# GATv2 node stage: gain and bias taken from ScalarE's copy into the weights and a bias matmul

**Profiler page.** How to read it: one execution, slowest core, us unless ns; L and a number is a source line. 1 busy time by engine, 2 the same in 40 slices (tenths; PEclk the granted TensorE clock), 3 DMA queues, 4 the chain that set the end, 5 groups by cost and what they waited for, 6 DMA issues and landing times. The chain is left out here.

```text
span 5390.3 us, 98111 instructions
## 1 busy us (share of the span) xinstructions
PE 3477.2 (65%) x20963; PEld 2435.6 (45%) x20964; DVE 3337.2 (62%) x13733; ACT 2244.1 (42%) x6490; POOL 3612.9 (67%) x4923
## 2 busy tenths in 40 slices
PE   4527699777788499969789999520009995100398
PEld 3417688676756244422267676420007774100133
DVE  6534488444488477778678888633508886153388
ACT  0005477676767244423278888400004441000155
POOL 2747577776645477727678888675755556757698
PEclk8659999999999799979899999755559996555699
DMA  1005489898889541101134444341129895311498
GB/s 30 1 21 158 148 275 278 237 261 245 249 267 285 190 130 52 53 15 38 36 125 149 143 149 143 116 125 35 41 80 290 290 291 157 87 32 41 153 342 299
DMA packets 550296, 816.07 MB, mean 151 GB/s; under 512 B 118278, under 2 KB 266957, under 8 KB 549794
## 3 DMA queue, kind: packets, MB, share of 16 engines
q1 hardware_dynamic: 396148, 559.30, 33.3%
q0 software_dynamic: 69184, 122.90, 9.3%
q10 hardware_dynamic: 84816, 132.30, 6.5%
HBM read 493.29 MB, written 329.46 MB: 153 GB/s over the span
## 5 line engine op out<-in xcount | busy, mean ns | idle before, releaser
L620 POOL DMA_INDIRECT agg_dst<-e_rows,e_put_i x392 | 390.7, 997 | 203.9 <-issue 118.8
L1868 POOL DMA_INDIRECT e_rows<-h,e_other_i x392 | 389.6, 994 | 150.8 <-issue 118.8
L1209 POOL TENSOR_TENSOR n_rstd<-n_rstd,minus_half 128x4 f32<-128x4 f32 x294 | 333.9, 1136 | 23.1
L689 POOL DMA_INDIRECT agg<-e_msg,e_put_i x196 | 195.2, 996 | 164.7 <-DVEq L718 113.4
L1222 ACT ACTIVATE n_o<-n_y_ps,n_shift,n_rstd 128x128 f32<-128x128 f32 x784 | 294.3, 459 | 13.1 <-POOL n_shift L1489 12.5
L364 POOL DMA_INDIRECT by_src<-s_pay_s,s_place_i x196 | 188.2, 960 | 111.0 <-issue 58.8
L2353 POOL TENSOR_TENSOR n_u<-n_u 128x512 f32<-128x512 f32 x98 | 124.6, 1271 | 205.3 <-DVE n_u L2300 205.3
L895 POOL DMA_INDIRECT x_rows<-x,d_other_i x196 | 185.9, 948 | 112.2 <-issue 58.5
L1690 POOL DMA_INDIRECT lg_rows<-x,e_other_i x196 | 186.2, 950 | 110.0 <-issue 59.4
L2154 PE MATMUL n_y_ps<-n_w,n_gt 128*128 128x128 f32 x1568 | 239.6, 275 | 0.0
L895 POOL DMA_INDIRECT y_rows<-m,s_other_i x196 | 186.4, 951 | 74.6 <-issue 54.3
(11 more groups left out here) (501 smaller groups left out, 11771.0 us busy)
## 6 DMA issues: line engine op xcount, KB each, us to landing
n_ag<-agg_dst SPq DMA_DIRECT2D x294, 264.0 KB, 3.9
n_hs<-h SPq DMA_DIRECT2D x196, 264.0 KB, 4.0
n_xs<-x SPq DMA_DIRECT2D x196, 256.0 KB, 4.2
agg_dst<-e_ev SPq DMA_DIRECT2D x196, 132.0 KB
y<-n_o ACTq DMA_DIRECT2D x98, 264.0 KB, 3.6
e1a_fed<-y SPq DMA_DIRECT2D x196, 132.0 KB
m<-e1a_ev SPq DMA_DIRECT2D x196, 132.0 KB
e1b_fed<-m SPq DMA_DIRECT2D x196, 132.0 KB
```

The costliest lines, as they stand in the source:

```text
L620: pool.indirect_dma_start(out=agg, out_offset=bass.IndirectOffsetOnAxis(ap=e.put_i[:, c:c + 1], axis=0), in_=rows[:, c, :], in_offset=None ...
L689: pool.indirect_dma_start(out=agg, out_offset=bass.IndirectOffsetOnAxis(ap=e.put_i[:, c:c + 1], axis=0), in_=msg[:, g % SLOTS, k, 0:out_wi ...
L1209: st(pool.tensor_tensor(rstd, rstd, keep.minus_half[:, :], ALU.pow))
L1868: pool.indirect_dma_start(out=rows[:, c, :], out_offset=None, in_=h, in_offset=bass.IndirectOffsetOnAxis(ap=e.other_i[:, c:c + 1], axis=0))\
```

**Old kernel.**

- time, median of 3 (lowest to highest): 5394.42 us (5392.03 to 5399.14)
- the profiled execution's own time: 5392.03 us
- its span: 5390.3 us
- busy share PE / DVE / ACT / POOL, whole span: 65% / 62% / 42% / 67%
- 2900 to 3300 us, inside the stage (55 blocks): PE / DVE / ACT / POOL busy: 365.17 / 349.62 / 344.37 / 351.95 us
- granted TensorE clock there: 1.00
- line 2216 (`move1`), mean of one there: 0.799 us
- line 2105 waiting for PE's line 2154 there: 1.5 us in total, 9 times

**Task.**

```python
def _layernorm(x, g, b):
    mu = jnp.mean(x, axis=-1, keepdims=True)
    var = jnp.mean((x - mu) ** 2, axis=-1, keepdims=True)
    return (x - mu) * jax.lax.rsqrt(var + LN_EPS) * g + b
...
    h = _gatv2(x, edge_index, edge_attr, Wl, bl, Wr, br, We, att, conv_bias)
    x1 = _layernorm(x + h, g1, beta1)
    f = jax.nn.gelu(x1 @ W1.T + b1, approximate=False) @ W2.T + b2
    return _layernorm(x1 + f, g2, beta2)
...
x = _layernorm(x + _L2_gnn_ref(x, ...), axis=-1)
```

**Patch.**

`move1` becomes a plain copy, so `xt1` holds the normalized rows without gain and constant. The gain g1 is multiplied into the rows of W1 (`w1g`) and into a diagonal matrix (`g1_diag`), which takes the identity's place in ffn2. The constant beta1 + b2 is split into three bf16 parts, copied four times each into a [3, 512] tile by small transfers, and added in ffn2 by one more matmul with a matrix of ones. Three more vectors are loaded as rows (g1, beta1, b2), one column fewer. The bias of ffn1 now has W1 times beta1 added.

```diff
-        names = ("g2", "beta2")
+        names = ("g1", "beta1", "b2", "g2", "beta2")
...
-        b1g, column, b1_b2 = ph.sb("b1g", [P, 2]), ph.sb("column", [P, 3]), ph.sb("b1_b2", [P, 1])
+        w1g, b1g, column, g1_diag = ph.sb("w1g", [P, 2, D]), ph.sb("b1g", [P, 2]), ph.sb("column", [P, 2]), ph.sb("g1_diag", [P, D])
...
+        bias_part, bias_parts = [ph.sb(f"bias_part{i}", [1, D], BF16) for i in range(3)], ph.sb("bias_parts", [3, GB, D], BF16)
+        parts_split, parts_in = ph.sem("parts_split"), ph.sem("parts_in")
...
-        n_weights = 16 * (len(names) + 9)
+        n_weights = 16 * (len(names) + 8)
...
-                for i, n in enumerate(("g1", "beta1", "b2")):
+                for i, n in enumerate(("g1", "beta1")):
                     sp.dma_start(column[:, i:i + 1], w[n].unsqueeze(1)).then_inc(weights, 16)
...
+
+                sp.wait_ge(parts_split, 1)
+                for i in range(3):
+                    for g in range(GB):
+                        sp.dma_start(bias_parts[i:i + 1, g, :], bias_part[i][:, :]).then_inc(parts_in, 16)
 
                 def load(turn, s):
...
-                link(dve.tensor_tensor(b1_b2[:, :], column[:, 1:2], column[:, 2:3], ALU.add))
+                link(dve.tensor_scalar(w1g[:, :, :], w1[:, :, :], column[:, 0:1], None, ALU.mult))
+                link(dve.tensor_scalar(g1_diag[:, :], keep.ident[:, :], column[:, 0:1], None, ALU.mult))
+
+                link(dve.tensor_tensor(vec["beta1"][:, :], vec["beta1"][:, :], vec["b2"][:, :], ALU.add))
+                split_bf16(dve, link, vec["beta1"][0:1, :], tmp[0:1, :], [p[:, :] for p in bias_part])
+                dve.sem_inc(parts_split, 1)
                 dve.wait_ge(folded, 1)
-                link(dve.tensor_tensor(b1g[:, :], b1[:, :], y_ps[0][:, 0, 0:2], ALU.subtract))
+                link(dve.tensor_tensor(b1g[:, :], y_ps[0][:, 0, 0:2], b1[:, :], ALU.add))
                 dve.sem_inc(w_ready, 1)
...
-                    ins = pe.matmul(y_ps[0][:, 0, j:j + 1], w1[:, j, :], column[:, 2:3], start=True, stop=True)
+                    ins = pe.matmul(y_ps[0][:, 0, j:j + 1], w1[:, j, :], column[:, 1:2], start=True, stop=True)
                 ins.then_inc(folded, 1)
                 pe.wait_ge(w_ready, 1)
+                pe.wait_ge(parts_in, 16 * 3 * GB)
 
                 def ffn2(turn, s):
                     done(pe, gelued, turn, s, 2)
                     bank_free(pe, normed2, turn, s, 1, BANKS)
+                    pe.matmul(y_ps[s % BANKS][:, :, :], keep.ones_b[0:3, :], bias_parts[:, :, :], start=True, stop=False,
+                              skip_group_check=True)
                     for g in range(GB):
-                        pe.matmul(y_ps[s % BANKS][:, g, :], xt1[:, s, g, :], keep.ident[:, :], start=True, stop=False,
+                        pe.matmul(y_ps[s % BANKS][:, g, :], xt1[:, s, g, :], g1_diag[:, :], start=False, stop=False,
                                   skip_group_check=True)
...
-                        ins = pe.matmul(f_ps[j][:, :, :], w1[:, j, :], xt1[:, s], start=True, stop=True)
+                        ins = pe.matmul(f_ps[j][:, :, :], w1g[:, j, :], xt1[:, s], start=True, stop=True)
...
-                    act.activation(xt1[:, s], t1_ps[:, :, :], ACT.Identity, bias=b1_b2[:, 0:1], scale=column[:, 0:1]).then_inc(moved1[s], 1)
+                    act.activation(xt1[:, s], t1_ps[:, :, :], ACT.Copy).then_inc(moved1[s], 1)
```

**Estimate beforehand.** The prediction took a loop over two blocks in node_gatv2, with almost no slack, as the bound. Its sum was 5394 + 13 (start) + 10 (matmul) = 5417 us; it predicted 5418 us, range 5406 to 5434 us.

**Outcome.** Change in run time: +0.64%.

The changed kernel takes 5428.80 us (median of 4 runs, 5424.95 to 5432.66) against 5393.23 us of the kernel before beside it: a ratio of 1.0064 with a 95% interval of 1.0047 to 1.0082, so slower by 0.6%. The profiled executions have spans of 5421.4 and 5390.3 us.

A forecast was written before the change was run, and what follows sets the result against it.

The forecast's parts named there:

- a loop over two blocks: In node_gatv2: VectorE statistics, GpSimd arithmetic, ScalarE's first norm, TensorE's turn to ffn2; almost no slack, so half counts.
- The prediction's 735 us over 98 blocks: Stage node_gatv2: claimed to take about 735 us for 98 blocks, 7.27 us each, with no engine full.
- The matmul leaves 0.21 us: TensorE ahead of ffn2: the added bf16 matmul shows 0.374 us, about 0.16 us overlapped, 0.21 us stays.
- the forecast 10: Added matmul on the loop over two blocks: half counts, 96 x 0.105 = 10 us.
- The start costs 13 us, nothing hiding it: Stage start: first addition moves from 2701.7 to about 2714.7, 13 us, counted in full.
- 1, 4 and 5.7 us: Stage start: two more weight loads 1 us, small VectorE operations 4 us, twelve bias-row transfers at 0.475 us each 5.7 us.
- ScalarE's copy, 0.2 us shorter, gives nothing: ScalarE's move1 falls from 0.80 to 0.58 us, but ScalarE next waits 0.69 us for GpSimd: no gain.
- The strongest way to the other side: ScalarE's 0.22 us is on the loop, matmul hidden: 22 us back against 13, 5386 us; chance of faster 0.05.
- The case named for no shared slack: Loop over two blocks without shared slack: each added matmul counts in full, 5428 us; no separate chance given.

**Why the prediction was right, and where its sum was short.**

The kernel became slower by 35.6 us (5393.23 to 5428.80 us, ratio 1.0064, interval 1.0047 to 1.0082). The main cause is one three-row bf16 matmul of 512 columns per block, put ahead of ffn2: alone in the old kernel it cost 21.9 us. The second is the start of the stage, where the first loads queue behind twelve small transfers: 12.9 us. The cheaper ScalarE copy gave nothing. The forecast was 5418 us, with 5406 to 5434; direction, both causes and their mechanisms held, and one term was sized at less than half. The two causes, each measured alone (21.9 us for the matmul, 13.3 us for the rest of the change), add up to 35.2 of the 35.6 us.

- *What bounds the stage is a loop over two blocks (VectorE's statistics, GpSimd's arithmetic, ScalarE's first norm, TensorE's turn to ffn2) with almost no slack, so half of what is added between the norm and ffn2's end counts.* Right. TensorE's stretch from the turn of the third norm's rows to ffn1 grew from 3.11 to 3.63 us, and the time per block (the period) from 7.28 to 7.51 us: 0.23 for 0.52. Followed from one statistics of ffn2's output to that of two blocks later, the loop took 14.58 us before and 15.09 us after, 0.51 us more for two blocks. (The prediction's 735 us over 98 blocks would be 7.50 us each; its 7.27 us is the steady period, and the rest is the filling and draining of the pipeline.) With the matmul moved one step earlier, into the time in which TensorE waits for ScalarE's norm, the period was 7.29 us and the kernel took 5404.2 us, although TensorE was the busiest there (381.9 us of 400). It is the place that costs, not the work.
- *The matmul leaves 0.21 us.* Here the sum failed. It took the 0.374 us duration less the overlap that f32 passes show, and so left out the weight loads. The trace has 0.52 us: 0.31 us to the next start, 0.11 us ahead and 0.10 us behind it. TensorE's weight loads had been idle 0.17 us before the load of the ones and 0.23 us before that of the diagonal, and both begin only with their own matmul, while the other f32 loads of ffn2 show no idle time; so the outer pieces are read as these two loads standing partly in the open. The term came to 22.7 us of steady loop in place of the forecast 10. With only a matmul over zeros in the old kernel the period was 7.52 us as well, so neither the diagonal nor the copy has a part in it. The Trainium skill (TensorE: Matmul & The Clock Gate, Back-to-back issue gap) gives N/2.4 + 2.5 ns, 216 ns for 512 columns, as the isolated spacing, and about 131 ns for 512 columns in a sustained stream, where it says that both the load and the matmul set the spacing. The trace agrees with neither figure for this one matmul among f32 ones: 310 ns to the next start. That the load counts too fits the idle entries above.
- *The start costs 13 us, nothing hiding it.* Right in size and kind: the first addition came 24.24 us after the stage's first transfer instead of 11.35. The parts were off and cancelled. The prediction names 1, 4 and 5.7 us, 10.7 in all, but moves the first load by 14.9 us; it gives no term for the other 4.2 us. In the trace the queue stands 2.9 us there, until the weights have landed. The twelve transfers took 7.50 us (0.625 us each) instead of 5.7, and the first addition began 3.7 us after the first load was issued instead of 4.2. The other two terms held: 0.95 us for the two more loads and 4.0 us of VectorE's work. With the loads issued ahead of these transfers the first addition came at 14.89 us, the stage was 6.9 us shorter and the kernel took 5421.6 us. With the matmul left out the start's cost stands alone: 5404.6 against 5391.3 us, 13.3 us.
- *ScalarE's copy, 0.2 us shorter, gives nothing, since ScalarE next waits for GpSimd.* Right. With the cheap copy and without the matmul the period was 7.29 us as before, and that wait grew from 46.5 to 56.7 us over 55 blocks, 0.19 us per block. The strongest way to the other side, the copy being on the loop and the matmul hidden (5386 us), is excluded: the same run took 5404.6 us, and the matmul alone cost 21.9 us.
- *The case named for no shared slack, each matmul counting in full: 5428 us.* It meets the measured 5428.8 us by accident. It counts 0.21 us in every block; the trace has 0.52 us once in two blocks.
- *Not in the sum:* the drain behind the last block is 2.3 us shorter than before (16.3 us instead of 18.6). With the loads issued first it was 17.7 us at the same period, so the longer period doesn't explain it alone. The cause stays open.

The trace's stage adds up to 33.2 us (12.9 + 22.7 - 2.4); the difference of the medians, 35.6 us, has an interval of 25 to 44 us.

What stays open is why these two weight loads begin only with their own matmul, while the f32 loads beside them begin about 0.1 us ahead of theirs. Both lie at a change between bf16 and f32 and between 3 and 128 rows; no run here parts the two, and none was made with one f32 row in place of three bf16 ones.

**What to carry to other kernels.**

Price a small matmul in a chain by the distance between the starts of its neighbours with and without it, its exposed weight loads included, and not by its columns: 0.52 us here for 512 bf16 columns. Count that as often as the limiting loop passes the place, here once in two blocks. Before folding work from one engine into another, find what ends the idle time behind the shortened operation; where it is a third engine, the saving turns into a longer wait. Where work must be added to a busy engine, put it into the slot in which that engine already waits, and issue set-up transfers behind the first data loads.

**What the runs showed of the hardware.**

- A single bf16 matmul of 3 rows between f32 matmuls cost 0.52 us on TensorE at a granted clock of 1.00 (2.4 GHz), while its own load and that of the next f32 matmul began only with their matmuls; behind ffn1 it cost the loop nothing.
- Twelve SBUF-to-SBUF transfers of one row of 128 bf16 values each kept SyncE's queue for 7.50 us in all four kernels that have them (0.625 us each), against 0.475 us from issue to issue for the loads from HBM beside them.
